# Layer 1's experts: 23 tiles padded to one expert each, against 16 unpadded tiles worked through as 23 items

### What does this kernel compute?

```python
h = h + _L1_ffn_ref(_layernorm(h, axis=-1), Wr, br, W1, b1, W2, b2)

def _L1_ffn_ref(x, Wr, br, W1, b1, W2, b2):      # D = 128, H = 512, O = 128, E = 8
    xf = x.reshape(-1, d)
    topk_logits, topk_idx = jax.lax.top_k(xf @ Wr + br, 1)
    topk_gates = jax.nn.softmax(topk_logits, axis=1)
    for e in range(E):
        oe = jax.nn.relu(xf @ W1[e] + b1[e]) @ W2[e] + b2[e]
        out = out + jnp.where((topk_idx[:, 0] == e)[:, None], topk_gates * oe, 0.0)
```

### What does the change do?

The tokens are sorted by expert without padding: 1968 tokens fill 16 tiles, the last one in part. A tile can hold tokens of more than one expert, so the work is a list of 23 items (16 tiles and 7 changes of expert), each one tile with one expert (`tile_at`, `expert`); `mask` holds, for each item, the rows of its tile that belong to its expert. All 16 gathered tiles stay in SBUF, and so do the 16 transposed ones (`xT_all`); ScalarE copies an item's tile out of them (`pick`) in place of the copy of the residual. An item's result, times its mask, is added to its tile's residual in place, and a tile is scattered from there once seven further items are done. Gathers and scatters are no longer issued in turn one for one. The routing before the gathers has three operations fewer and works with 16 in place of 23 tiles; the lists of the items are made after `take`. The loops are written out in full on every engine. Removed lines of the steps are those of the kernel above.

```diff
-NT = (T + NE * 127) // 128
+NT = (T + 127) // 128
+NI = NT + NE - 1
...
-        row = [region(8, 2 * D, off=2 * D * i) for i in range(4)]
-        h_kept = [arena[:, spare + 2560 + D * i:spare + 2560 + D * (i + 1)] for i in range(4)]
-        xtT = [region(8, 128, off=1024 + 128 * i) for i in range(2)]
-        ot = [region(8, 128, off=1280 + 128 * i) for i in range(4)]
+        rows = region(0, NT * 2 * D).rearrange("p (t c) -> p t c", c=2 * D)
+        rows_flat = region(0, NT * 2 * D)
+        xT_all = region(7, NT * 128)
+        xt = [region(8, 128, off=128 * i) for i in range(2)]
+        ot = [region(8, 128, off=256 + 128 * i) for i in range(2)]
...
+            def tokens_across(t):
+                pe.wait_ge(x_ld[t % 4], (t // 4 + 1) * 16)
+                if t >= 2:
+                    pe.wait_ge(x_ev, t - 1)
+                tr(ps[t % 2][:, 0:128], rows[:, t, 0:D]).then_inc(x_tr, 1)
+            def expert_of(i):
+                return pe.value_load(expert[0:1, i:i + 1], min_val=0, max_val=NE - 1)
+            def up(i, e):
+                pe.wait_ge(x_cp, i + 1)
+                mm(ps[2 + i % 2][:, 0:F1], xt[i % 2], fw1[:, bass.ds(e * F1, F1)], start=True, stop=True).then_inc(h_mm, 1)
...
+            for i in range(NI):
+                if i + 2 < NI:
+                    up(i + 2, e[i + 2])
+                if i + 3 < NT:
+                    tokens_across(i + 3)
+                if i + 1 < NI:
+                    hidden_across(i + 1)
+                out(i, e[i])
+                if i + 3 < NI:
+                    e[i + 3] = expert_of(i + 3)
...
+            def features(t):
                 act.wait_ge(x_tr, t + 1)
+                fn(col(xT_all, t, 128), ps[t % 2][:, 0:128], ACT.Copy).then_inc(x_ev, 1)
+            def pick(i):
+                act.wait_ge(x_ev, min(i, NT - 1) + 1)
+                if i >= 2:
+                    act.wait_ge(h_mm, i - 1)
+                t = act.value_load(tile_at[0:1, i:i + 1], min_val=0, max_val=NT - 1)
+                fn(xt[i % 2], xT_all[:, bass.ds(t * 128, 128)], ACT.Copy).then_inc(x_cp, 1)
+            def down(i):
+                act.wait_ge(hb_tr, i + 1)
+                fn(hbT[i % 2], ps[4 + i % 2][:, :], ACT.Relu).then_inc(hb_ev, 1)
+            act.wait_ge(exp_i, 2)
+            for i in range(3):
+                features(i)
+                pick(i)
+            down(0)
+            for i in range(NI):
+                if i + 3 < NT:
+                    features(i + 3)
+                if i + 3 < NI:
+                    pick(i + 3)
+                if i + 1 < NI:
+                    down(i + 1)
...
-                    pool.wait_ge(h_keep, t - 3)
-                nc.gpsimd.indirect_dma_start(row[t % 4], None, rows_d,
+                    pool.wait_ge(x_tr, t - 3)
+                nc.gpsimd.indirect_dma_start(rows[:, t, :], None, rows_d,
                                              bass.IndirectOffsetOnAxis(ap=take[:, t:t + 1], axis=0))\
                     .then_inc(x_ld[t % 4], 16)
+            def scatter(t):
+                pool.wait_ge(o_s, t + NE)
+                nc.gpsimd.indirect_dma_start(out_d, bass.IndirectOffsetOnAxis(ap=give[:, t:t + 1], axis=0),
+                                             rows[:, t, D:], None, bounds_check=T - 1, oob_is_err=False)\
+                    .then_inc(y_st[t % 4], 16)
             for t in range(6):
                 gather(t)
             pool.wait_ge(give_s, 1)
-            for t in range(NT):
-                pool.wait_ge(o_s, t + 1)
-                nc.gpsimd.indirect_dma_start(out_d, bass.IndirectOffsetOnAxis(ap=give[:, t:t + 1], axis=0),
-                                             ot[t % 4], None, bounds_check=T - 1, oob_is_err=False)\
-                    .then_inc(y_st[t % 4], 16)
-                if t + 6 < NT:
-                    gather(t + 6)
+            for i in range(NI):
+                if i + 6 < NT:
+                    gather(i + 6)
+                if i >= NE - 1:
+                    scatter(i - NE + 1)
...
-            own(V.tensor_tensor(cmp1[:], cnt[:, 0, :, None].to_broadcast([128, NE, NB]),
-                                C("thr")[:, None, :].to_broadcast([128, NE, NB]), ALU.is_gt))
-            own(V.tensor_reduce(cnt[:, 1, :], cmp1[:], AX, ALU.add))
-            own(V.tensor_tensor_scan(cnt[:, 2, :], C("ones")[:, 0:NE], cnt[:, 1, :], 0.0, ALU.mult, ALU.add))
-            own(V.tensor_tensor(cnt[:, 3, :], cnt[:, 2, :], cnt[:, 1, :], ALU.subtract))
-            own(V.tensor_scalar(cnt[:, 3, :], cnt[:, 3, :], 128.0, None, ALU.mult))
+            own(V.tensor_tensor_scan(cnt[:, 2, :], C("ones")[:, 0:NE], cnt[:, 0, :], 0.0, ALU.mult, ALU.add))
+            own(V.tensor_tensor(cnt[:, 3, :], cnt[:, 2, :], cnt[:, 0, :], ALU.subtract))
...
+            own(V.tensor_tensor(cmp1[:], cnt[:, 2, :, None].to_broadcast([128, NE, NT - 1]),
+                                C("thr")[:, None, :].to_broadcast([128, NE, NT - 1]), ALU.is_gt))
+            own(V.tensor_reduce(cnt[:, 1, :], cmp1[:], AX, ALU.add))
+            own(V.tensor_tensor(cnt[:, 1, :], cnt[:, 1, :], C("e8"), ALU.add))
+            own(V.tensor_tensor(past[:], cnt[:, 1, None, 0:NE - 1].to_broadcast([128, NI, NE - 1]),
+                                C("item")[:, :, None].to_broadcast([128, NI, NE - 1]), ALU.is_lt))
+            own(V.tensor_reduce(item_of, past[:], AX, ALU.add))
+            V.tensor_copy(expert[:], item_of).then_inc(exp_i, 1)
+            own(V.tensor_tensor(item_to, C("item"), item_of, ALU.subtract))
+            V.tensor_copy(tile_at[:], item_to).then_inc(exp_i, 1)
             own(V.tensor_scalar(held[:, 2, :], held[:, 0, :], 0.0, None, ALU.is_equal))
             own(V.scalar_tensor_tensor(held[:, 3, :], held[:, 2, :], C("none"), held[:, 1, :], ALU.mult, ALU.add))
             V.tensor_copy(give[:], held[:, 3, :]).then_inc(give_s, 1)
-            own(V.tensor_tensor(cmp2[:], cnt[:, 2, None, :].to_broadcast([128, NT, NE]),
-                                C("tile")[:, :, None].to_broadcast([128, NT, NE]), ALU.is_le))
-            own(V.tensor_reduce(tl[:, 0, :], cmp2[:], AX, ALU.add))
-            own(V.memset(expert[:, NT:], 0))
-            V.tensor_scalar(expert[:, 0:NT], tl[:, 0, :], float(NE - 1), None, ALU.min).then_inc(exp_i, 1)
-            dve.wait_ge(exp_i, 1)
+            for n in range(2):
+                own(V.tensor_tensor(passed[:], past[:], cnt[:, 0, None, n:NE - 1 + n].to_broadcast([128, NI, NE - 1]), ALU.mult))
+                own(V.tensor_reduce(it[:, 2 + n, :], passed[:], AX, ALU.add))
+            own(V.tensor_scalar(it[:, 4, :], item_to, 128.0, C("token"), ALU.mult, ALU.add))
+            own(V.tensor_tensor(it[:, 5, :], it[:, 4, :], it[:, 2, :], ALU.is_gt))
+            own(V.scalar_tensor_tensor(it[:, 6, :], it[:, 3, :], cnt[:, 0, 0:1], it[:, 4, :], ALU.add, ALU.is_ge))
+            own(V.tensor_tensor(mask, it[:, 5, :], it[:, 6, :], ALU.mult))
+            dve.wait_ge(exp_i, 2)
             dve.wait_ge(fb_in, 16)
...
+            def up(i):
+                e = dve.value_load(expert[0:1, i:i + 1], min_val=0, max_val=NE - 1)
+                dve.wait_ge(h_mm, i + 1)
+                V.tensor_tensor(hb[i % 2], ps[2 + i % 2][:, :], fb[:, bass.ds(e * F1, F1)], ALU.add).then_inc(hb_s, 1)
+            def out(i):
+                e = dve.value_load(expert[0:1, i:i + 1], min_val=0, max_val=NE - 1)
+                t = dve.value_load(tile_at[0:1, i:i + 1], min_val=0, max_val=NT - 1)
+                dve.wait_ge(o_mm, i + 1)
+                own(V.tensor_tensor(ot[i % 2], ps[6 + i % 2][:, 0:D], fb[:, bass.ds(NE * F1 + e * D, D)], ALU.add))
+                sums_t = rows_flat[:, bass.ds(t * 2 * D + D, D)]
+                if i >= 1:
+                    dve.wait_ge(o_s, i)
+                V.scalar_tensor_tensor(sums_t, ot[i % 2], mask[:, i:i + 1], sums_t, ALU.mult, ALU.add).then_inc(o_s, 1)
+            up(0)
+            up(1)
+            for i in range(NI):
+                if i + 2 < NI:
+                    up(i + 2)
+                out(i)
```

More of the change, by code:

```diff
@@ L61 @@
 for _n, _c in (("ident", 128), ("block", 128), ("block8", 8), ("slot", CAP), ("tri", 128), ("ones", 128),
-               ("e8", NE), ("e8m", NE), ("thr", NB), ("tile", NT), ("mhalf", BG), ("first", NT + 1),
+               ("e8", NE), ("e8m", NE), ("thr", NT - 1), ("item", NI), ("mhalf", BG), ("first", NT + 1),
                ("token", 1), ("batch", NB), ("r128", 128), ("none", 1), ("tap0", 1), ("tap1", 1)):
@@ L66 @@
 NCC = _at
-BODY = 8
-NT_LOOP = 4 + (NT - 5) // BODY * BODY
 NSLOT = 17
@@ L91, in constants @@
     put("e8m", np.arange(NE)[None] - NE)
-    put("thr", 128 * np.arange(NB)[None])
-    put("tile", np.arange(NT)[None])
+    put("thr", 128 * np.arange(1, NT)[None])
+    put("item", np.arange(NI)[None])
     put("mhalf", -0.5)
@@ L233, in build @@
         cnt = sb("cnt", [128, 4, NE])
[L234 to L237, removed]
+        past = region(8, NI * (NE - 1), off=512).rearrange("p (i e) -> p i e", i=NI)
```

(66 more changed lines are left out.)

### Where does the old version spend its time?

The page is one execution under the profiler, slowest core; times in us unless marked ns, Lnnn a source line. Parts: engine busy times, 40 slices in busy tenths (PEclk is TensorE's granted clock), DMA queues, the critical chain, the costliest instruction groups (busy, mean ns, idle before and its releaser), DMA issues.

```text
span 408.2 us, 6815 instructions
## 1 busy us (share of the span) xinstructions
PE 312.4 (77%) x2279; PEld 246.1 (60%) x2280; DVE 242.2 (59%) x662; ACT 206.1 (50%) x572; POOL 150.6 (37%) x190
## 2 busy tenths in 40 slices
PE   0489878587162899995999679999888239898992
PEld 0369776444062745494898558888777216665662
DVE  5896657707635723446667768888965733454441
ACT  2447652677561353248557877888752003333430
POOL 0223910604770800019000234454551052767753
PEclk9999999789655799999999969999998558999998
DMA  8920000000000000000699980095405021222220
GB/s 300 419 52 2 1 2 0 3 0 0 0 0 1 2 0 0 1 2 0 140 159 199 147 149 5 10 392 212 136 2 126 0 53 30 73 63 62 68 47 7
DMA packets 26768, 29.19 MB, mean 72 GB/s; under 512 B 17138, under 2 KB 22229, under 8 KB 26224
## 3 DMA queue, kind: packets, MB, share of 16 engines
q1 hardware_dynamic: 24896, 24.75, 22.8%
q0 software_dynamic: 1840, 4.03, 3.7%
HBM read 21.72 MB, written 7.55 MB: 72 GB/s over the span
## 4 chain that ended last, share of the span: by engine, by line
PE 49%; DVE 26%; ACT 9%; issue 6%; POOL 5%; DMA 4%; POOLq 0%; DVEq 0%; ACTq 0%
PE ps L364 10%; PE ps L580 5%; PE ps L648 4%; PE ps L738 3%; PE ps L660 3%; PE ps L528 3%; PE ps L753 3%; PE ps L551 3%; DMA arena<-rows,take 3%; PE ps L588 3%; DVE st L1128 3%; DVE arena L1159 2%; PE ps L621 2%; ACT arena L802 2%; PE ps L521 2%
## 5 line engine op out<-in xcount | busy, mean ns | idle before, releaser
L364 PE MATMUL ps<-cc,arena 123*123 123x123 f32 (+5 forms) x435 | 70.7, 297 | 50.0 <-ACT arena L802 20.7
L364 PEld LDWEIGHTS ps<-cc,arena 123*123 123x123 f32 (+5 forms) x435 | 55.5, 168 | 81.0 <-issue 47.1
L1083 POOL TENSOR_TENSOR arena<-arena,sums 123x492 f32<-123x492 f32 x32 | 31.9, 1006 | 72.3 <-DVE sums L1387 72.2
L951 ACT ACTIVATE arena<-ps,nmax 123x123 f32<-123x123 f32 x128 | 45.3, 404 | 11.0 <-DVE nmax L1382 11.0
L1035 POOL TENSOR_TENSOR shift<-mv,cc 123x4 f32<-123x4 f32 x19 | 6.1, 320 | 95.5 <-DVE mv L1131 94.5
L993 ACT ACTIVATE arena<-ps 128x128 f32<-128x128 f32 x23 | 6.4, 278 | 56.8 <-PE ps L364 56.8
L802 ACT ACTIVATE arena<-arena,shift,rs 123x128 f32<-123x128 f32 x60 | 24.6, 483 | 19.4 <-POOL shift L1042 19.4
L1095 POOL DMA_INDIRECT arena<-rows,take x23 | 22.6, 984 | 25.6 <-DVE take L1497 18.9
L951 ACT ACTIVATION_READ_ACCUMULATOR arena<-ps,nmax 123x1 f32 x128 | 31.8, 248 | 0.0
L1105 POOL DMA_INDIRECT out<-arena,give x23 | 23.1, 1005 | 21.9 <-DVE arena L1521 15.1
L1512 DVE TENSOR_TENSOR arena<-ps,arena 128x512 f32<-128x512 f32 x23 | 15.9, 692 | 24.6 <-PE ps L738 24.6
(11 more groups left out here) (231 smaller groups left out, 778.8 us busy)
## 6 DMA issues: line engine op xcount, KB each, us to landing
arena<-fw SPq DMA_DIRECT2D x2, 2048.0 KB, 10.7
v_rows<-wb_sb SPq DMA_DIRECT2D x4, 960.0 KB
arena<-v_rows SPq DMA_DIRECT2D x4, 960.0 KB
arena<-fb SPq DMA_DIRECT2D x1, 2560.0 KB, 9.6
wb_sb<-wb SPq DMA_DIRECT2D x1, 2392.0 KB, 14.9
arena<-xT SPq DMA_DIRECT2D x4, 500.0 KB, 7.3
rows<-arena SPq DMA_DIRECT2D x8, 240.0 KB
arena<-wc SPq DMA_DIRECT2D x1, 832.0 KB, 8.4
```

The costliest lines, as they stand in the source:

```text
L364: return nc.tensor.transpose(out, in_, ident[0:p, 0:p])
L951: last = fn(col(es[i % 2][u % 2], 4 * (u // 2) + a), ps[4 + u][0:L, a * L:(a + 1) * L], ACT.Exp, bias=nmax[:, u, a:a + 1], accum_out=sums[ ...
L1083: nc.gpsimd.tensor_tensor(half, half, sums[:, 2 * (i % 2) + 1, u, :, None].to_broadcast([L, 4, L]), ALU.mult).then_inc(es_n, 1)
```

### How long did it take before?

| | us |
|---|---|
| median of 3 runs (lowest to highest) | 411.94 (410.01 to 412.79) |
| the profiled execution, its own time | 410.02 |
| its span in the profile | 408.2 |
| its mean granted TensorE clock, as a share of full speed | 0.904 |
| busy time in the span: PE, VectorE, ScalarE, GpSimd | 312.4, 242.2, 206.1, 150.6 |

### What happened to the run time?

New time over old: 0.9884, so faster.

The kernel with the change takes 406.69 us (405.0 to 407.05), against 411.84 us for the kernel before in the same comparison; the ratio is 0.9884, 95% interval [0.9843, 0.9926]. The profiled execution took 405.0 us, its span is 403.1 us.

What follows compares the result with a forecast made beforehand. GpSimd's turn of scatter and gather, 2.6 us, was taken to bound the last stage. 411.9 - 4.2 (pace) - 1.5 (ahead of the first gather) = 406.2 us, range 400.5 to 412.0 us.

Steps and rivals of the forecast that it cites:

- its largest term: Last stage: the pace comes to near 2.45 us an item, giving back 22 x 0.15 to 0.2, about 4.2 us.
- GpSimd's turn of scatter and gather: Last stage: scatter 1.01 us, gather 0.98 and 0.30 of issue before each, 2.6 us, set the pace against TensorE's 2.30.
- the turns of the loop: Last stage: the loop's turns go too with the change; no size given.
- The second reading: GpSimd from 350 us on: 21 scatters took 54.7 us, 2.6 us each.
- takes GpSimd out as the limit: Last stage: 7 gathers and 7 scatters fewer, gathers run ahead; at TensorE's own pace 6.6 us would come back.
- the load of the tile's number: VectorE and ScalarE, last stage: pace near 2.45 us; at worst load or pick costs 0.4 us or more an item, about 416 us.
- VectorE's 0.64 and 0.35 us of idle time: VectorE's step of 2.3 us, last stage: these two parts were taken as mostly loads of the expert's number.
- the routing gets 1.5 us shorter: Ahead of the first gather: three small VectorE operations of 0.2 to 0.3 us go, five get narrower, about 1.5 us.
- The new lists and masks: After the routing: they are made while the first gather is under way; no cost was added to the sum.

### Why was the prediction right, and where its terms were off?

The time came out where it was forecast, 406.69 us for 406.2, but its largest term was off, and two effects that it did not have made up for most of that. The number came out by luck.

**That GpSimd's turn of scatter and gather set the old pace** was right, but for the turns of the loop. A scatter of 1.01 us, a gather of 0.98 and twice 0.30 of issue do make 2.6 us. The second reading given for it, 54.7 us of GpSimd's work and idle time over 21 scatters, is no proof: these hold only 15 gathers, and 8.1 us in which GpSimd waited for VectorE. The tiles of the kernel before took 59.04 / 22 = 2.68 us each on average. With its loops written out and nothing else changed they took 2.57 us, and 17 transposes waited for gathers that had not landed, so the turns of the loop, which the prediction named and gave no price, cost 2.5 of the 59.04 us in the profiles. With 20 of the 23 scatters left out as well, the tiles came every 2.30 us and the first-to-last time fell from 56.54 to 49.48 us.

**That the change takes GpSimd out as the limit** was right too: after it, 33.1 of the 37.0 us of idle time before GpSimd's transfers from 340 us on end with VectorE or TensorE.

**That the pace falls to about 2.45 us and gives back 4.2 us** is the step that failed. The pace came to 2.65 to 2.68 us for most items, and the time from the first to the last item fell by 1.5 us only, 59.04 to 57.53. The mechanism that holds it back, the load of the tile's number on VectorE and on ScalarE, had been named, but put at less than half of what it takes. On ScalarE the load and its address stand for 0.67 us between a copy and the pick, in a loop of 2.68 us from one first matmul to the next. On VectorE what is left of loads and addresses fills 0.43 and 0.70 us of a loop of 2.64 us, and 0.60 of the 0.70 us are the tile's load. The prediction counted the two as pressure on TensorE's step; they are closed loops, each longer than TensorE's 2.3 us. It also took VectorE's 0.64 and 0.35 us of idle time in the old step as mostly loads of the expert's number; the rows themselves say that TensorE's work ended both, and with the tile's number fixed on VectorE the one load that is left leaves 0.10 us before the output bias. So the old step of 2.3 us on VectorE had slack, and the new one has none. Fixing the tile's number on VectorE alone gave 401.98 us, on ScalarE alone 406.52, which is nothing, and on both 397.45.

**The main cause of the outcome**, then: removing GpSimd's turn opened the way to TensorE's pace of 2.3 us and less, and the two loads of the tile's number, on VectorE and on ScalarE, closed it again at about 2.67. They cost 9.2 us, 406.69 against 397.45 (8.8 us by the ratios to the kernel before, 0.9884 and 0.9671), and leave 1.2% of gain where 3.3% lay open. From the first to the last item the change, at 57.53 us, does not even beat the old kernel with its loops written out, which took 56.54 us there and 408.48 us in all.

**That the routing gets 1.5 us shorter** was right: 13.29 us became 11.86, by three operations fewer and five narrower ones. The new lists and masks did stay off the path: they end at 332.31 us, about 0.9 us after the first gather landed, but VectorE's first bias is due only at 335.84.

**Two terms that the prediction did not have** make up for 2.0 of the 2.7 us of missing pace: 1.09 us between `take` and the first output bias, and 0.95 us behind the last. The first is not shown to be the change's: the granted clock of TensorE rose at another moment. Engine by engine in windows of 1 us (the window and its length; busy us and, in brackets, operations of TensorE, its weight loads, VectorE, ScalarE, GpSimd; then the granted clock, the DMA share, GB/s), before and after:

```profile
336.00:337.00 1.00, 1.00 (x3) 0.18 (x1) 0.00 (x0) 0.00 (x0) 0.69 (x2) 0.50 0.48 119
...
339.00:340.00 1.00, 1.00 (x5) 0.80 (x4) 0.43 (x1) 0.00 (x0) 0.00 (x0) 0.50 0.00 0
340.00:341.00 1.00, 1.00 (x5) 0.47 (x4) 0.26 (x1) 0.60 (x1) 0.00 (x0) 0.94 0.00 0
```

```profile
335.00:336.00 1.00, 1.00 (x3) 0.52 (x2) 0.16 (x1) 0.07 (x1) 0.77 (x1) 0.50 0.45 131
336.00:337.00 1.00, 1.00 (x3) 0.17 (x3) 0.53 (x1) 0.34 (x2) 0.35 (x1) 0.71 0.49 119
337.00:338.00 1.00, 1.00 (x7) 0.76 (x6) 0.68 (x1) 0.55 (x2) 0.59 (x1) 1.00 0.04 12
```

Before, TensorE stayed at 0.50 (1.2 GHz) until about 340.1 us, 5.0 us after the first matmul of the experts; after, it rose to 1.00 (2.4 GHz) at about 336.6, 3.0 us after it, so the second of those matmuls took 1.47 instead of 2.07 us and the four transposes behind it 0.60 instead of 1.05 us, together 1.05 of the 1.09 us; from the first matmul to the rise TensorE was busy nearly all the time in both. With the tile's number fixed on VectorE alone, which changes nothing up to there, the clock rose late and the piece took 342.08 - 328.08 = 14.00 us again. The second, the shorter end, was not tried: from the start of the last scatter to the end of the span it is 5.0 us in the kernel before and with its loops written out, 3.9 us after the change and 3.5 us with three scatters, so it is shorter where there are fewer scatters, but what takes the time stays open.

### What carries over to other kernels?

When a limit is taken away, look for the next closed loop, not for the next busy engine: sum the latencies around each ring of waits, with the loads of indices that stand in it. A number that an engine reads from memory to form an address sits in that engine's order of work; load it earlier, beside an operation that runs long enough to cover it, or keep it out of the ring. When two rings have the same length, one experiment that opens one of them shows nothing; open both, then each.

### What did the runs show of the hardware?

A load of one number from SBUF and the address made from it took 0.67 us on ScalarE between a copy and the pick that waits for it (0.03 us without the load), and the tile's load added 0.60 us before VectorE's output bias (0.70 us of idle time with it, 0.10 without), more than the 0.31 and 0.29 us operations they serve. A load can run beside the operation that was issued before it. In the late items, which have no copy to wait for, ScalarE's pick comes right behind the ReLU:

```profile
374.00 0.60 ACT L998 ACTIVATE arena<-ps 128x512 f32<-128x512 f32 x1 [1.00 <-PE ps L368]
374.69 0.31 ACT L994 ACTIVATE arena<-arena 128x128 f32 x1
```

374.69 - 374.00 = 0.69 us from one start to the next, of which only 0.09 us are idle; with the tile's numbers fixed it is 369.42 - 368.93 = 0.49 us, so here the load costs 0.20 us and not 0.67. So idle time before an operation, VectorE's 0.43 us before the bias of the hidden values for instance, is what sticks out of a load and not its length. The Trainium skill, page "DMA: Bandwidth & Descriptors", section "Latency and other measured facts", puts the floor of a `tensor_load` at about 600 ns, and does not say on which engine; ScalarE's 0.67 us and the 0.60 us that the tile's load adds on VectorE agree with it.

TensorE's granted clock rose from 0.50 to 1.00 (1.2 to 2.4 GHz) 3.0 us after the first matmul of this stage in one profile and 5.0 us in another, and the slower matmuls and transposes in between make up 1.05 of the 1.09 us by which the first output moved. So a difference of one microsecond in a stage that begins at the lower clock is not yet a difference between two kernels.
